# Neighbour sums taken from normalised rows, W applied to the sums afterwards

### What does this kernel compute?

```python
x = x + _L0_gnn_ref(_layernorm(x), adj, W, b)      # per head: adj @ (layernorm(x) @ W) + b
xf = _layernorm(x)
logits = xf @ Wg + bg                               # 8 experts, the best one is used
out_row = (relu(xf @ W1[e] + b1[e]) @ W2[e] + b2[e]) * softmax_score
x = x + out_row
```

### Which lines change?

A block is now four tiles of output (512 columns), and its sums over the 26 tiles of input are cut into two units of 13; blocks 0 and 1 are interleaved, the last block has 256 columns and one unit. The parts of the normalised rows (scaled by 2048) are the stationary operand and the adjacency the moving one, so the sums come out transposed; ScalarE copies them out and TensorE multiplies them with W, two projections per block, between matmuls of the next block. For each group (a unit, or a piece of one of the first four) TensorE reads VectorE's decision ahead of the group and takes the float32 or the 16-bit path. The bias is added by VectorE in place of a DMA that accumulates. Loads of x and of the first adjacency come in pieces, and b2 is loaded later, after the expert weights 1 to 3.

```diff
+X_PIECES = ((0, 4), (4, 8), (8, 14), (14, TILES))
+FIRST_K = ((0, 4), (4, 7), (7, 10), (10, HALF_K))
+HALVES = ((0, 7), (7, HALF_K))
+def units():
+    order = [(0, 0, HALF_K), (1, 0, HALF_K), (0, HALF_K, TILES), (1, HALF_K, TILES)]
+    for b in range(2, BLOCKS - 1):
+        order += [(b, 0, HALF_K), (b, HALF_K, TILES)]
+    return order + [(BLOCKS - 1, 0, TILES)]
...
         # SyncE
-            for c in range(ADJ_BUFS):
-                sp.dma_start(adj_sb[c], adj[c]).then_inc(s_adj[c], 16)
+            load_x(0)
+            load_first(0)
+            load_x(1)
+            load_first(1)
+            load_x(2)
+            load_first(2)
+            load_first(3)
+            load_unit(1)
+            load_x(3)
+            load_unit(2)
+            sp.dma_start(w_sb[:, :, :], w_gnn).then_inc(s_wg, 16)
+            load_unit(3)
...
             load_expert(2)
             load_expert(3)
+            sp.wait_ge(s_row, CHUNKS - 1)
+            sp.dma_start(b2_sb.rearrange("p e d -> p (e d)"), b2.to_broadcast([P, E * D])).then_inc(s_b2, 16)
...
         # ScalarE
+            def high_part(t):
+                act.wait_ge(s_xn, t + 1)
+                nc.scalar.activation(parts[:, t * CT:(t + 1) * CT, 0, :], xn_full[:, t * CT:(t + 1) * CT, :],
+                                     ACT.Copy).then_inc(s_hi, 1)
+            def keep_aggregate(b):
+                act.wait_ge(s_agg, LAST_UNIT[b] + 1)
+                for f in range(DK):
+                    nc.scalar.activation(aggT[b][:, f, 0:WIDTHS[b]], p_agg[b % 2][:, f, 0:WIDTHS[b]],
+                                         ACT.Copy).then_inc(s_aggT, 1)
...
         # TensorE
-                        nc.tensor.matmul(p_agg[c % 2][:, j, 0:D], adj_half[c % ADJ_BUFS][:, k, j * P:(j + 1) * P, 1],
-                                         h_parts[:, k, part, :], start=k == 0 and part == 0, stop=k == TILES - 1 and part == 1)
+            def fast_sums(u, k):
+                b, k0, _ = UNITS[u]
+                for f in range(DK):
                     for part in range(2):
+                        last = nc.tensor.matmul(p_agg[b % 2][:, f, 0:WIDTHS[b]], parts[:, k, part, f * P:(f + 1) * P],
+                                                adj_half[u][:, :, k - k0, :, 1], start=k == 0 and part == 0,
+                                                stop=k == TILES - 1 and part == 1)
+            def slow_sums(u, k):
+                for f in range(DK):
+                    last = nc.tensor.matmul(p_agg[b % 2][:, f, 0:WIDTHS[b]], xn_full[:, k, f * P:(f + 1) * P],
+                                            adj_f32[u][:, :, k - k0, :], start=k == 0, stop=k == TILES - 1)
+            def project(c):
+                b, j0 = c // 2, (c % 2) * CT
+                pe.wait_ge(s_aggT, DK * (b + 1))
+                if c >= 2:
+                    pe.wait_ge(s_free, c - 1)
+                for j in range(CT):
+                    for f in range(DK):
+                        last = nc.tensor.matmul(p_x[c % 2][:, j, :], aggT[b][:, f, (j0 + j) * P:(j0 + j + 1) * P], w_sb[:, f, :],
+                                                start=f == 0, stop=f == DK - 1)
+                last.then_inc(s_proj, 1)
...
-            for c in range(CHUNKS - 1):
-                settle(chunk(c), c)
+            flags(0)
+            for g in range(len(GROUPS)):
+                again = learn_redo(g)
+                with pe.If(again > 0):
+                    group(g, slow_sums)
+                with pe.Else():
+                    group(g, fast_sums)
...
         # VectorE
-            dve.wait_ge(s_wg, 16)
-            for k in range(DK):
-                nc.vector.tensor_tensor(xn[:, 0, k, :], w_sb[:, k, :], w_sb[:, k, :], ALU.mult).then_inc(s_wsq, 1)
+            def add_b(t):
+                nc.vector.tensor_tensor(x_sb[:, t * CT:(t + 1) * CT, :], x_sb[:, t * CT:(t + 1) * CT, :],
+                                        b_bc[:, :].unsqueeze(1).to_broadcast([P, CT, D]), ALU.add).then_inc(s_xb, 1)
...
+            finish_sums(2)
+            router(1, 0, 4)
+            finish_shifts(2)
+            router(1, 4, 8)
+            finish_sums(3)
+            router(1, 8, 10)
+            finish_shifts(3)
+            decide(11)
+            router(1, 10, DOTS)
...
+            copy_h(0)
             finish_sums(CHUNKS - 1)
-            copy_h(0)
-            finish_shifts(CHUNKS - 1)
+            dve.wait_ge(s_b2, 16)
```

More of the change, by code:

```diff
@@ L49 @@
 EARLY = 1
[L51 to L58, removed]
+FX_AT = 20
+CHECKS = 4
+JUNK = 2048
+FLAGS_AT = 7
+WARM_START = 20
 VALUES = 2
@@ L69, with groups @@
 DOTS = CT * E
-ONEHOT_AT, RANK_AT, TABLE_AT = EARLY_CHUNKS, EARLY_CHUNKS + 1, CHUNKS - 1
 SKIP = 100000.0
-SCALE_EXP = 201
-INV_EXP = 254 - SCALE_EXP
-assert CHUNK_WORDS % CHECK_PARTS == 0 and SLOT_TILES % FFN_RING == 0 and EARLY_SLOTS % FFN_RING == 0
+SCALE = 2048.0
+def units():
[3 more added lines that the diff above has]
+    return order + [(BLOCKS - 1, 0, TILES)]
+UNITS = units()
+WIDTHS = [min(WIDE, NPAD - b * WIDE) for b in range(BLOCKS)]
+LAST_UNIT = [max(u for u in range(CHUNKS) if UNITS[u][0] == b) for b in range(BLOCKS)]
+def groups():
+    found = [(0, k0, k1, i, i + 1) for i, (k0, k1) in enumerate(FIRST_K)]
+    for u in range(1, CHUNKS):
+        _, k0, k1 = UNITS[u]
+        if u < 4:
+            found += [(u, k0 + a, k0 + z, 2 * h, 2 * h + 2) for h, (a, z) in enumerate(HALVES)]
+        else:
+            found.append((u, k0, k1, 0, CHECKS))
+    return found
+GROUPS = groups()
+GROUPS_TO = [sum(g[0] <= u for g in GROUPS) for u in range(CHUNKS)]
+assert len(UNITS) == CHUNKS and WIDTHS[-1] == CT * P and TILES % 2 == 0
+assert SLOT_TILES % FFN_RING == 0 and EARLY_SLOTS % FFN_RING == 0
 assert EARLY_K * P - E * (P - 1) > (EARLY_SLOTS - 1) * P
@@ L197, in build @@
         fxT = cut.take(D).rearrange("p (k t) -> p k t", t=P)
+        SCRATCH = EARLY_K * D - cut.at
+        scratch = cut.take(SCRATCH)
+        b2_sb = cut.take(E * D).rearrange("p (e d) -> p e d", d=D)
         cut = Cut(route, 540)
@@ L219, in routing_buffers @@
             b["slot_mask"] = bf16(big.take(tiles * P // 2), tiles, P)
-            b["in_tile"] = bf16(big.take(tiles * slots // 2), tiles, slots)
+            b["in_tile"] = bf16(small.take(tiles * slots // 2), tiles, slots)
             b["tile_mask"] = bf16(small.take(tiles * VALUES * slots // 2), tiles, VALUES, slots)
@@ L235, in build @@
         yb = cut2.take(D)
-        turned = [x_words[:, (CHUNKS - 2) * CT * D:(CHUNKS - 1) * CT * D], cut2.take(CT * D)]
+        turned = [cut2.take(CT * D) for _ in range(2)]
         turned = [t.rearrange("p (c k t) -> p c k t", c=CT, k=DK) for t in turned]
-        late = routing_buffers(Cut(scratch, EARLY_K * D - E * D), cut2, TILES, LATE_SLOTS)
-        p_agg = [ps(f"p_agg{s}", [P, CT, 512]) for s in range(2)]
+        late = routing_buffers(Cut(scratch, SCRATCH), cut2, TILES, LATE_SLOTS)
+        p_agg = [ps(f"p_agg{s}", [P, DK, WIDE]) for s in range(2)]
         p_T = [ps(f"p_T{s}", [P, CT, DK, P]) for s in range(2)]
@@ L275, in build @@
         s_xn = sem("xn_ready")
[L276 to L281, removed]
+        s_hi = sem("xn_high_parts_ready")
+        s_lo = sem("xn_low_parts_ready")
+        s_xb = sem("b_added_to_x")
         s_gateT = sem("gate_transposed")
@@ L401, in _, with row_rstds, low_part @@
             pool.dma_start(b1_sb[:, :, :], b1).then_inc(s_small, 16)
+            pool.dma_start(b_bc[:, :], b_gnn.to_broadcast([P, D])).then_inc(s_small, 16)
             chain = Chain(pool, s_pool)
             chain.mark(pool.memset(ident[:, :], 0.0))
-            chain.mark(pool.memset(zeros[:, :], 0.0))
             chain.mark(pool.memset(padding[:, :], 0.0))
             chain.mark(pool.memset(rows[:, :, :, D:ROW], 0.0))
+            pool.wait_ge(s_half, 1)
+            def row_rstds(t):
+                pool.wait_ge(s_var, t + 1)
+                pair = rstd[:, t % AHEAD, :]
+                pool.tensor_tensor(pair, pair, minus_half[:, 0:CT], ALU.pow).then_inc(s_rstd, 1)
+            def low_part(t):
+                pool.wait_ge(s_hi, t + 1)
+                pool.tensor_tensor(parts[:, t * CT:(t + 1) * CT, 1, :], xn_full[:, t * CT:(t + 1) * CT, :],
+                                   parts[:, t * CT:(t + 1) * CT, 0, :], ALU.subtract).then_inc(s_lo, 1)
+            row_rstds(0)
+            row_rstds(1)
+            for t in range(5):
+                row_rstds(t + 2)
+                low_part(t)
+            low_part(5)
+            low_part(6)
             chain.wait()
@@ L423, in _ @@
                           allow_small_or_imprecise_dtypes=True).then_inc(s_const, 1)
[L426 to L446, removed]
-            pool.memset(score_out[:, :, 1], 0.0).then_inc(s_score, 1)
[L449 to L457, removed]
+            row_rstds(7)
+            row_rstds(8)
+            for t in range(7, CHUNKS):
+                if t + 2 < CHUNKS:
+                    row_rstds(t + 2)
+                low_part(t)
```

(297 more changed lines are left out.)

373 lines of the change are left out of this document (110 added, 263 removed).

### What does the profiler show before the change?

The page is one execution under the profiler, slowest core; times in us unless marked ns, Lnnn a source line. Parts: engine busy times, 40 slices in busy tenths (PEclk is TensorE's granted clock), DMA queues, the critical chain, the costliest instruction groups (busy, mean ns, idle before and its releaser), DMA issues.

```text
span 481.2 us, 9436 instructions
## 1 busy us (share of the span) xinstructions
PE 451.9 (94%) x2752; PEld 345.4 (72%) x2753; DVE 240.7 (50%) x934; ACT 211.6 (44%) x413; POOL 147.9 (31%) x253
## 2 busy tenths in 40 slices
PE   6998899989989999989799999999999999999990
PEld 5777788878868888866576667676767676767670
DVE  5883016666665889674386343434343434343430
ACT  1577966656664779332228632323222222222220
POOL 5477222222222042241224233232323233333320
PEclk9999999999989999999999999999999999999997
DMA  8992899999999989999311101000001010101000
GB/s 256 444 427 80 131 323 319 347 306 327 365 403 374 382 288 175 391 346 425 137 25 34 35 22 35 23 26 18 29 18 32 22 32 22 37 22 34 17 15 6
DMA packets 16883, 81.24 MB, mean 169 GB/s; under 512 B 5696, under 2 KB 11126, under 8 KB 13768
## 3 DMA queue, kind: packets, MB, share of 16 engines
q1 hardware_dynamic: 9096, 66.88, 35.8%
q0 software_dynamic: 7744, 13.77, 13.1%
HBM read 74.70 MB, written 7.53 MB: 171 GB/s over the span
## 4 chain that ended last, share of the span: by engine, by line
PE 82%; DVE 6%; DMA 4%; issue 3%; ACT 2%; POOL 1%; DVEq 0%; SPq 0%; POOLq 0%; ACTq 0%
PE p_agg L737 29%; PE p_y L884 22%; PE p_agg L862 22%; PE p_agg L874 5%; DMA x_sb<-x_rows,row_in 3%; DVE stats L946 2%; DVE xn L971 2%; PE p_T L801 1%; ACT arena L575 1%; DMA x_sb<-x 1%; PE p_agg L708 1%; DVE mv L953 1%; DVE nmr L961 1%; PE p_y L684 0%; PE p_S L742 0%
## 5 line engine op out<-in xcount | busy, mean ns | idle before, releaser
L737 PE MATMUL p_agg<-arena 128*128 128x256 f16 x1352 | 154.8, 275 | 4.2 <-issue 3.5
L737 PEld LDWEIGHTS p_agg<-arena 128*128 128x128 bf16 x1352 | 131.0, 99 | 18.8 <-issue 1.4
L884 PE MATMUL p_y<-arena,reuse 128*128 x496 | 117.4, 380 | 0.7 <-issue 0.7
L862 PE MATMUL p_agg<-arena,x_sb 128*128 x256 | 115.5, 594 | 0.2 <-issue 0.2
L884 PEld LDWEIGHTS p_y<-arena,reuse 128*128 128x128 f32 x496 | 91.7, 190 | 24.3 <-issue 14.6
L575 ACT ACTIVATE arena<-arena 128x1664 bf16<-128x1664 uint16 x52 | 82.7, 1590 | 42.0 <-DMA arena<-adj 37.9
L463 POOL DMA_INDIRECT x_sb<-x_rows,row_in x33 | 34.4, 1044 | 159.6 <-DVE reuse L1280 152.2
L862 PEld LDWEIGHTS p_agg<-arena,x_sb 128*128 128x128 f32 x256 | 46.1, 190 | 46.5 <-issue 46.4
L631 ACT ACTIVATE reuse<-p_agg,b_now 128x128 f32<-128x128 f32 x124 | 35.4, 368 | 39.4 <-PE p_agg L874 39.4
L1262 DVE COPY reuse<-p_agg 128x512 f32<-128x512 f32 x32 | 22.1, 691 | 60.8 <-PE p_agg L862 60.7
L1275 DVE TENSOR_TENSOR reuse<-p_y,x_sb 128x256 f32<-128x256 f32 x31 | 13.2, 425 | 77.8 <-PE p_y L884 77.0
(11 more groups left out here) (164 smaller groups left out, 370.7 us busy)
## 6 DMA issues: line engine op xcount, KB each, us to landing
arena<-adj SPq DMA_DIRECT2D x13, 3328.0 KB, 13.7
arena<-w_exp SPq DMA_DIRECT2D x8, 2048.0 KB, 11.2
x_rows<-rows POOLq DMA_DIRECT2D x13, 258.0 KB, 7.7
x_sb<-b_gnn POOLq DMA_DIRECT2D x13, 256.0 KB, 8.7
x_sb<-x SPq DMA_DIRECT2D x1, 2304.0 KB, 13.0
x_sb<-x SPq DMA_DIRECT2D x1, 1024.0 KB, 5.1
x_sb<-b SPq DMA_DIRECT2D x1, 1024.0 KB, 16.1
x_sb<-x_rows,row_in POOLq DMA_INDIRECT x33, 2.8
```

Source lines behind the costliest of these rows:

```text
L737: nc.tensor.matmul(p_agg[c % 2][:, j, 0:D], adj_half[c % ADJ_BUFS][:, k, j * P:(j + 1) * P, 1], h_parts[:, k, part, :], start=k == 0 and p ...
L862: last = nc.tensor.matmul(p_h[:, n * 512:(n + 1) * 512], fxT[:, k, :], arena[:, bass.ds(at + (k * HID + n * 512), 512)], start=k == 0, sto ...
L884: last = nc.tensor.matmul(p_y[:, 0:D], hT_sb[:, j, :], arena[:, bass.ds(at + (DK * HID + j * D), D)], start=j == 0, stop=j == HB - 1)
```

### How long did it take before?

| | us |
|---|---|
| median of the runs | 487.78 |
| the profiled execution: its own time / its span | 482.93 / 481.2 |
| TensorE matmul busy in the span | 451.9 (94%) |
| VectorE busy | 240.7 (50%) |
| ScalarE busy | 211.6 (44%) |
| GpSimd busy | 147.9 (31%) |
| sums over the adjacency, line 737, busy | 154.8 |
| expert layer, lines 862, 874 and 884, busy | 265.1 |

### Faster or slower?

Slower: a run takes 0.76% more time than it did.

The changed kernel takes 490.48 us (median of 20 runs, 487.59 to 492.67), the kernel before, on the same chips, 487.57 us (20 runs, 484.15 to 493.78). The ratio is 1.0076, with a 95% interval of 1.0057 to 1.0094: slower by 0.8%. The profiled execution took 492.36 us, with a span of 490.5 us.

The account below looks back on a forecast made before the run. TensorE sets the pace to about 210 us; unit 0 near 28 us, plus 138 for units, 22 projections, 7 decisions, ends sums near 195, 14 us earlier; with a few us at the hand-over, 468 us, between 453 and 486.

Parts of the forecast that it names:

- the start: Start of the sums: they need only a pair of normalised rows, no longer all of h; first rows there at 6.4 us.
- the twelve units: Sums on TensorE after unit 0: twelve units add 138 us, at 11.5 us a unit.
- the projections: Projections now stand between the sums on TensorE: 24.4 us for 13, twelve of them 22 us.
- the decisions: Nineteen decisions that TensorE must read before entering a group: 0.4 us each, 7 us.
- the rate of the sums: Strided operand now streams in TensorE's sums, expected at the same rate: 221 ns per 512 columns, 11.5 us a unit.
- seven pairs, and unit 0, are done near 28 us: Start of the sums: VectorE takes an estimated 2.3 us per pair, so seven pairs and unit 0 finish near 28 us.
- units 1 and 2 overlap the rest: Early sums: after the first seven pairs, units 1 and 2 run while the remaining rows are prepared.
- The rival that decisions come late: VectorE busy with the router delays each decision: nineteen waits of 2.28 us, 43 us, time about 505 us; slower: 0.12.
- the hand-over to the experts: Between sums and experts a 6.84 us gather held everything; bias and weight loads move there, so only a few us won.

### Why was the prediction wrong?

It forecast 468 us, between 453 and 486, and faster by over 2% with a chance of 0.72; a time within 2% had 0.16. Measured were 490.5 us, slower by 0.8%. The sums were to end near 195 us and ended at 215.6 us.

**The main cause.** The sums started 27.5 us sooner (17.7 against 45.2 us in the traces), but lasted 197.9 instead of 163.8 us, 34.1 us more. Of this 20.8 us are the projection with W: before, it ran beside VectorE's normalising; now twelve of thirteen stand between the sums, 1.73 us each, on the engine that sets the pace there. Leaving half of every projection out took 6.5 us off the changed kernel, but 2.4 us off the kernel before. Another 7.9 us are waits: TensorE waits 13.7 us within the sums, before 5.8 us. Putting ScalarE's checks of one unit ahead of a normalisation took 5.5 us off by itself (485.02 us); with that, another order of the first loads and the first gathers moved ahead, the kernel took 482.31 us, 8.2 us less. The last 5.4 us are about what matmuls cost that ran slower behind such waits, at granted clocks of 0.50 to 0.76; no run tested that alone.

The projections were in the forecast; what it missed is the rest. Against its end of 195 us the start cost 6.7 us more, the twelve units 3.2, waits 12 and slower matmuls and small operations 7, while the projections cost 1.2 us less and the decisions 7, which together is the 20.7 us by which the sums ended late.

**Right: the rate of the sums.** The step was that 512 columns of the strided operand stream at the rate of 256: 11.5 us a unit. Measured were 11.77 us, with 11.81 us for a chunk before. The Trainium skill, "TensorE: Matmul & The Clock Gate", section "Back-to-back issue gap", gives 262 cycles for 256 columns and 518 for 512 as the gap of a matmul taken alone (109 and 216 ns at 2.4 GHz), so that the change would gain nothing to speak of there; the trace agrees within 5%, with 114 and 226 ns. The 131 ns that the section states for a sustained stream of 512 columns are not reached here.

**Right: the projections.** Twelve between the sums were put at 22 us; they are 20.8 us. This was the largest cost that the forecast added, and it was there.

**Wrong: the start.** The step that failed first was "seven pairs, and unit 0, are done near 28 us", from VectorE's pace of an estimated 2.3 us per pair (from 6.4 us, seven pairs end at 22.5 us; the rest of the 28 was not worked out). Unit 0 was done near 34.7 us (44 of its 52 matmuls by 32.9 us, eight more at 0.23 us). VectorE is not free to run at that pace: statistics of pair 2, which wait for the second piece of rows until 13.96 us, stand ahead of the normalising of pair 1 and of the first decision, and later decisions stand ahead of later pairs (for the second one VectorE waits 2.98 us). Loading all rows first left VectorE waiting 10.59 us for a decision and made the kernel 6 us slower. With only the second piece of rows ahead, the first adjacency piece came at 13.73 us, and the sums started at 17.75 us as before: the start needs both loads, and the first decision behind them.

**Wrong: "units 1 and 2 overlap the rest", and twelve units in 138 us.** This counted matmuls and no waits. The units themselves take 12 x 11.77 = 141.2 us. Beside them stand 12.0 us of waits after unit 0: 2.5 us for low parts, 6.4 us for checks, 3.1 us for the gather. The checks are the point that the prediction left out: a wait on one engine's program order became a wait of TensorE. Some 7 us more are slower matmuls behind such waits and small operations between the sums. So 34.7 + 141.2 + 20.8 + 12 + 7 is 215.7 us.

**Wrong: the decisions.** Nineteen at 0.4 us were put at 7 us (7.6 by these figures). In the steady part a unit with its decision takes 11.77 us, 52 matmuls at 226 ns, and no gap is seen: the decision is made while TensorE still has sums to do. Where nothing hides it, it costs more than 0.4 us. VectorE writes the first decision of the changed kernel at 16.2 us:

```profile
16.20 0.14 DVE L1088 TENSOR_SCALAR redo<-low_top 1x1 int32<-1x1 f32 x1
```

The first sum starts 1.41 us behind its end, at 17.75 us. The profile names GpSimd's low part as what ended that wait, but in six traces of the changed kernel and its variants the first sum starts 0.25 to 0.60 us behind the low part and always 1.40 to 1.42 us behind the decision. With the checks moved ahead, the decision of unit 4 was exposed in the same way, with 1.38 us.

The rival that decisions come late, with 43 us, named the kind of loss that came, but on other engines and at about a fifth of the size: 8.9 us ahead of TensorE's flag matmuls after the start, all from ScalarE's checks or GpSimd's low parts.

**Wrong: the hand-over to the experts.** "A few us of it as won" became a loss: the first gathers stand behind GpSimd's step for chunk 10 and are issued at 204.1 us, though their slot table is ready at 196.3 us, and TensorE waits 3.1 us where it waited 0.46 us before. With the gathers moved ahead, that wait is 0.34 us. Behind the sums nothing was won either: 274.9 us in the trace, against 272.2 before, and 1.73 us of it are the thirteenth projection.

### What carries over to other kernels?

Work that moves from a stage where another engine sets the pace into one where this engine does so can cost its full time, however little it cost before; halve it in both places and compare (6.5 us here, 2.4 us there). When the start of a long stage is brought forward, write down for each engine what stands in its program ahead of the first thing that stage needs: a statement put first for another purpose holds all behind it. And moving a load ahead helps only if no other load is needed at the same point.

### What did the runs show of the hardware?

A stationary operand with a stride of 4 bytes for 2-byte values became a moving one at no visible cost (114 ns for 256 columns before, 226 ns for 512 after). The Trainium skill, "SBUF — State Buffer", section "Door 1: The DMA port swizzle", says that accesses within one 16-byte line run at full bandwidth if there are at least two of them; here there are four, and the trace agrees.

The DMA's rate falls soon after the start. Forty equal slices of the first 14 us in the changed kernel:

```profile
GB/s 0 0 0 0 0 94 199 94 281 386 398 398 386 410 433 386 418 424 332 135 95 44 20 53 76 70 82 120 240 319 340 293 149 196 187 348 310 389 395 404
```

From 7.0 to 9.5 us it is 20 to 95 GB/s; the kernel before has such a dip at about the same time. In the changed kernel the second piece of rows, which is not through by then, lands at 13.96 us. The cause was not tested.

TensorE's first eight sums took 3.57 us, 446 ns each instead of 226, after 7.25 us without work; the clock granted from 17.7 to 21.2 us was 0.50, the lower level of 1.2 GHz. The 24 behind the wait of 2.46 us at 53.8 us took 7.16 us, with a clock of 0.76 granted from 53.8 to 61 us. In the run with the second piece of rows loaded first the same wait stands there, but the 24 took 5.58 us, at a clock of 1.00. So a wait can cost TensorE more than its own length, and the same wait does not always do so. The mean granted clock was 0.965 to 0.975 in all 20 runs of the changed kernel, and 0.976 to 0.993 in the 38 runs of the kernel before that stood beside the experiments.
